# A four-layer network on eight cores: output products inside the attention blocks, a later wait for normalised tokens, feed forward weights loaded in the layer norm ahead

## The edit

The output products move into the attention block. Their weights are loaded at its start. For the wide attention three quarters of a head's sums are read back one step early (`load_early`), the last quarter when the last step is stored. The seven first heads are loaded from `normed` into the tiles of the projected queries during the last head, and the last divided head is laid beside them from SBUF, without DRAM. In the wide attention the products of the first six heads are made ahead of that, and the last two heads are added. VectorE then adds bias and tokens in one operation of 128 partitions for each of the 4 blocks of columns, and ScalarE writes the plain output for the feed forward. The layer norms ahead of the attentions no longer wait for the augmented tokens; TensorE waits for them ahead of the values. The narrow attention's second sum of halves goes in the middle of the values, in another bank. The feed forward weights are cleared and loaded in the block of ln_1.

```diff
+        if setup is not None and taug is not None:
+            augmented = setup.augmented
...
-                sp.wait_ge(augmented, 16 * HALVES * NB)
+                if setup is None:
+                    sp.wait_ge(augmented, 16 * HALVES * NB)
+        elif setup is not None:
+            @block.gpsimd
+            def _(pool):
+                setup.clear(pool)
+            @block.sync
+            def _(sp):
+                setup.load(sp)
...
+            pe.wait_ge(setup.augmented, 16 * N // ALL.block)
...
+                if own is not None and n == NCH // 2:
+                    pe.wait_ge(lo_done, NJ)
+                    own.add_halves(pe, 1, psJ[:, 0, :])
                 values(n)
-            if own is not None:
-
-                for k in range(2):
-                    pe.wait_ge(copied[k], len(range(k, NCH, 2)))
-                own.add_halves(pe, 1, ps[:, 0, :])
...
-                own.take(dve, 1, slices[1][1], ps[:, 0, :])
+                own.take(dve, 1, slices[1][1], psJ[:, 0, :])
...
+    T_EARLY = AFTER + 1 - NCH
+    PIECES = P // hd
+    SIDE_LOADS = PIECES if APART else 1
...
+        inner = HEADS * hd
+        K = min(inner, P)
+        G = inner // K
+        heads_out = [x.bitcast(F32) for x in (qk.hi[0][:], qk.lo[0][:])[0:G]]
+        FROM = (K - 2 * hd) if hd == COL else 0
+        w_o, b_o = sb("w_o", [K, G, C]), sb("b_o", [P, 1])
+        out_banks = [psS[:, 0, :], psS[:, 1, :], psS[:, 2, :], psM[:, 0, :]]
...
+            def load_piece(u, k):
+                sp.dma_start(sides[k::PIECES], bass.AP(part.tensor, u * P * NQ + PIECE * k,
+                                                       [[NQ, hd], [COL * NQ, SIDES], [1, PIECE]])).then_inc(back, 16)
+            def load_early(u):
+                stored_through(steps * (u + 1) - 2)
+                if u >= 1:
+                    sp.wait_ge(divided, u)
+                for k in range(PIECES - 1):
+                    load_piece(u, k)
             def load_back(u):
                 stored_through(steps * (u + 1) - 1)
-                if u >= 1:
-
-                    sp.wait_ge(divided, u)
-                sp.dma_start(sides[:], bass.AP(part.tensor, u * P * NQ, [[PIECE, P], [COL * NQ, SIDES], [1, PIECE]])
-                             ).then_inc(back, 16)
+                if APART:
+                    load_piece(u, PIECES - 1)
+                else:
+                    if u >= 1:
+                        sp.wait_ge(divided, u)
+                    sp.dma_start(sides[:], bass.AP(part.tensor, u * P * NQ, [[PIECE, P], [COL * NQ, SIDES], [1, PIECE]])
+                                 ).then_inc(back, 16)
...
+            def load_normed():
+                wait_layout(sp, HEADS - 1)
+                sp.wait_ge(normed_stored, 16 * (HEADS - 1))
+                for g in range(G):
+                    have = min(K, (HEADS - 1) * hd - K * g)
+                    sp.dma_start(heads_out[g][0:have, :], normed[K * g:K * g + have, :]).then_inc(normed_loaded, 16)
             def store_normed(u):
                 sp.wait_ge(divided, u + 1)
+                if u == HEADS - 1:
+                    sp.wait_ge(normed_loaded, 16 * G)
+                    sp.dma_start(heads_out[G - 1][K - hd:K, :].rearrange("d (k n) -> d k n", n=PIECE), whole[:]
+                                 ).then_inc(last_laid, 16)
+                    return
                 sp.dma_start(bass.AP(normed.tensor, u * hd * NQ, [[PIECE, P], [1, PIECE]]), whole[:]
                              ).then_inc(normed_stored, 16)
             PER_STORE = 16 * (1 + SIDES) if APART else 16
+            sp.dma_start(w_o[:], w_out.rearrange("(g k) c -> k g c", g=G)).then_inc(w_out_here, 16)
+            for b in range(HALVES):
+                sp.dma_start(b_o[rows(b), :], b_out).then_inc(w_out_here, 16)
...
-                for lag, do in ((T_LOAD, load_back), (T_REC, store_rec), (T_REC_BACK, load_rec), (T_NORMED, store_normed)):
-                    for u in head_at(n, lag):
+                for lag, do in ((T_EARLY, load_early), (T_LOAD, load_back), (T_REC, store_rec), (T_REC_BACK, load_rec),
+                                (T_NORMED, store_normed)):
+                    for u in head_at(n, lag) if do is not load_early or APART else ():
                         do(u)
-            sp.wait_ge(normed_stored, 16 * HEADS)
+                if HEADS - 2 in head_at(n, T_NORMED + 1):
+                    load_normed()
+            sp.wait_ge(last_laid, 16)
...
+            def add_heads(j, g, r, start, stop):
+                for b in range(HALVES):
+                    at = tk.n * b + tk.block * j
+                    mm = pe.matmul(out_banks[j][rows(b), 0:tk.block], w_o[r, g, :], heads_out[g][r, at:at + tk.block],
+                                   start=start, stop=stop, skip_group_check=True)
+                return mm
+            pe.wait_ge(exp_done, SLOTS)
+            pe.wait_ge(item_done, len(items))
+            pe.wait_ge(w_out_here, 16 * (1 + HALVES))
+            pe.wait_ge(normed_loaded, 16 * G)
+            for j in range(tk.blocks) if FROM else ():
+                for g in range(G):
+                    mm = add_heads(j, g, slice(0, K if g < G - 1 else FROM), g == 0, False)
+                mm.then_inc(most_added, 1)
+            pe.wait_ge(last_laid, 16)
+            if FROM:
+                pe.wait_ge(most_added, tk.blocks)
+            for j in range(tk.blocks):
+                add_heads(j, G - 1, slice(FROM, K), not FROM, True).then_inc(outputs_ready, 1)
...
+            for j in range(tk.blocks) if plain is not None else ():
+                act.wait_ge(outputs_done, j + 1)
+                act.activation(plain[:, tk.cols(j)], out_banks[j][:, 0:tk.block], ACT.Identity, bias=b_o[:]).then_inc(plain_done, 1)
...
-                    dve.wait_ge(back, 16 * (u + 1))
+                    dve.wait_ge(back, 16 * SIDE_LOADS * (u + 1))
...
-def attention_output(nc, core, tk, name, hd, normed, w_out, b_out, finish):
...
+            for j in range(tk.blocks):
+                dve.wait_ge(outputs_ready, j + 1)
+                dve.scalar_tensor_tensor(onto[:, tk.cols(j)], out_banks[j][:, 0:tk.block], b_o[:], onto[:, tk.cols(j)],
+                                         ALU.add, ALU.add).then_inc(outputs_done, 1)
...
+class FeedForwardWeights:
...
+    def clear(self, pool):
+        pool.memset(self.w1s[:], 0.0).then_inc(self.cleared, 1)
+        pool.wait_ge(self.cleared, 1)
+        pool.memset(self.wvs[:], 0.0).then_inc(self.cleared, 1)
+    def load(self, sp):
+        w1, wv, w2 = self.given
+        sp.dma_start(self.w2s[:], w2.rearrange("(f k) c -> k f c", f=self.F // P)).then_inc(self.here, 16)
+        sp.wait_ge(self.cleared, 2)
+        for b in range(HALVES):
+            sp.dma_start(self.w1s[rows(b), b, :], w1).then_inc(self.here, 16)
+            sp.dma_start(self.wvs[rows(b), b, :], wv).then_inc(self.here, 16)
+def gated_feed_forward(nc, core, tk, y, x1, weights):
...
-        @block.sync
-        def _(sp):
-            sp.wait_ge(cleared, 2)
-            for b in range(B):
-                sp.dma_start(w1s[rows(b), b, :], w1).then_inc(w_here, 16)
-                sp.dma_start(wvs[rows(b), b, :], wv).then_inc(w_here, 16)
-            sp.dma_start(w2s[:], w2.rearrange("(f k) c -> k f c", f=FH)).then_inc(w_here, 16)
-
-        @block.gpsimd
-        def _(pool):
-            pool.memset(w1s[:], 0.0).then_inc(cleared, 1)
-            pool.wait_ge(cleared, 1)
-            pool.memset(wvs[:], 0.0).then_inc(cleared, 1)
-
         @block.tensor
         def _(pe):
-            pe.wait_ge(w_here, 16 * (2 * B + 1))
+            pe.wait_ge(w_here, 16 * weights.LOADS)
...
+            plain = qk.hi[1][:, 0:tk.n].bitcast(F32) if with_plain else None
+            attention(nc, core, tk, name, hd, qk, 2 if tk is OWN else NB, V, *room, w_out, b_out, onto, plain)
+            return plain
...
+            Y = attend(own, "a2", 32, ALL, T2, d["a2_out"], d["a2_out_b"], T2, True)
+            X1 = own.enter_context(nc.sbuf_tensor("X1", [P, ALL.n], F32))
+            weights = FeedForwardWeights(nc, own, d["a2_w1"], d["a2_wv"], d["a2_w2"])
+            layer_norm(nc, core, ALL, "ln_1", T2, X1, gain=lg[:, 0:1], shift=lg[:, 1:2], setup=weights)
+            gated_feed_forward(nc, core, ALL, Y, X1, weights)
...
-        normed = attend("a3", 8, OWN, T3, ((T2, T3), (X2, X3)))
-
-        def to_x(dve, part, bias, j, b):
-            xb = X3[rows(b), OWN.cols(j)]
-            return dve.scalar_tensor_tensor(xb, part, bias[rows(b), :], xb, ALU.add, ALU.add)
-        attention_output(nc, core, OWN, "o3", 8, normed, d["a3_out"], d["a3_out_b"], to_x)
+        with ExitStack() as own:
+            attend(own, "a3", 8, OWN, T3, d["a3_out"], d["a3_out_b"], X3, False, ((T2, T3), (X2, X3)))
```

(56 more changed lines are left out.)

## What the kernel has to compute

```python
x = x + _L0_conv_ref(_gn(x), ...)             # 7 x 7 neighbourhood attention
x = _L1_conv_ref(x, ...)                      # triplet gates
t = _to_tokens(x)
t = t + _L2_attn_ref(_ln_t(t), ...)
t = t + _L2_ffn_ref(_ln_t(t), ...)            # mixture of experts
t = t + _L3_attn_ref(_ln_t(t), ...)
t = t + _L3_ffn_ref(_ln_t(t), ...)            # mixture of experts

def _L2_attn_ref(x, ...):                     # here x is the normalised t
    q, k, v = split(x @ w_qkv.T)
    o = softmax(q @ k.T * HD ** -0.5) @ v     # for each head
    y = o @ w_out.T + b_out
    x1 = _layernorm(y + x, ln1_g, ln1_b)
    ff = gelu(y @ w1.T) * (y @ wv.T)
    return _layernorm(ff @ w2.T + x1, ln2_g, ln2_b)

def _L3_attn_ref(x, ...):
    return (softmax(q @ k.T * D ** -0.5) @ v) @ proj_w.T + proj_b
```

## Baseline

| what | value |
|---|---|
| median of three runs | 2377.0 us |
| profiled execution, its own time | 2373.54 us |
| its span (slowest core) | 2371.8 us |
| cores | 2349.6 to 2371.8 us |
| granted TensorE clock, mean of a core | 0.911 to 0.924 |
| PE / DVE / ACT / POOL busy | 89% / 68% / 57% / 48% |
| last slots' matmul of the wide attention ends | about 1679.5 us |
| one transfer of normalised tokens into the augmented tile (98 KB), issue to landing | 2.2 us |
| narrow attention, the last head's store of `normed` issued | 2316.02 us |

### Profiler output for the unedited kernel

One profiled execution on the slowest core, in us unless ns is written; L12 is line 12 of the kernel. 1 busy time (PEld: TensorE's weight loads), 2 busy tenths in 40 slices (PEclk: granted clock), 3 DMA queues, 4 the chain that ended last, 5 costly groups with the idle time before them and its releaser, 6 DMA issues. The chain is left out here.

```text
span 2371.8 us, 46009 instructions; the slowest of 8 cores (2349.6 to 2371.8 us)
## 1 busy us (share of the span) xinstructions
PE 2101.6 (89%) x15641; PEld 1298.8 (55%) x15641; DVE 1609.4 (68%) x3989; ACT 1358.4 (57%) x3011; POOL 1140.1 (48%) x1039
## 2 busy tenths in 40 slices
PE   7799999559999999999999999999476998999984
PEld 3677777245555555555555555555144555555542
DVE  4687888367778777787877778785134664777742
ACT  2688888214665666666666666666122553466662
POOL 3112111012999999889999999999202002000000
PEclk9899999557999999999999999999675898799995
DMA  5222231112203121121212212010303001112101
GB/s 174 42 47 43 49 55 29 37 38 42 54 14 82 27 62 47 41 54 27 79 30 55 54 41 68 13 55 17 102 6 70 1 1 23 20 30 29 27 21 26
DMA packets 101009, 102.61 MB, mean 43 GB/s; under 512 B 71287, under 2 KB 89496, under 8 KB 97768
## 3 DMA queue, kind: packets, MB, share of 16 engines
q1 hardware_dynamic: 100776, 99.67, 18.5%
HBM read 44.37 MB, written 26.63 MB: 30 GB/s over the span
## 5 line engine op out<-in xcount | busy, mean ns | idle before, releaser
L1652 DVE TENSOR_REDUCE a_part_max<-a_psM 128x1 f32<-128x448 f32 (+1 forms) x1600 | 983.1, 671 | 300.5 <-PE a_psM L1518 299.8
L1625 ACT ACTIVATE a_prob<-a_psS 128x448 f32<-128x448 f32 (+1 forms) x1800 | 822.0, 542 | 365.2 <-PE a_psS L1532 360.4
L1532 PE MATMUL a_psS<-a_QS,a_KS 97*128 97x448 f32 (+1 forms) x1800 | 675.1, 392 | 11.2 <-DMA a_QS<-a_neg 7.2
L1518 PE MATMUL a_psM<-a_KS,a_QS 96*128 96x448 f32 (+1 forms) x1792 | 661.7, 391 | 19.1 <-DVE a_part_max L1652 13.3
L1426 POOL TENSOR_TENSOR a_sums<-a_sums,a_prob 128x448 f32<-128x448 f32 x448 | 522.2, 1166 | 64.3
L1426 POOL TENSOR_TENSOR a_sums<-a_prob 128x448 f32<-128x448 f32 x448 | 510.4, 1159 | 33.4 <-ACT a_prob L1625 33.3
L1532 PEld LDWEIGHTS a_psS<-a_QS,a_KS 97*128 97x128 f32 x1800 | 339.0, 190 | 269.4 <-ACT a_prob L1625 142.9
L1547 PE MATMUL a_psO<-a_prob,a_V 128*32 128x448 f32 (+1 forms) x3456 | 398.7, 543 | 0.0
L1518 PEld LDWEIGHTS a_psM<-a_KS,a_QS 96*128 96x128 f32 (+1 forms) x1792 | 335.8, 192 | 111.6 <-DVE a_part_max L1652 74.4
L525 ACT ACTIVATE na_S<-na_S,na_low 112x280 f32<-112x280 f32 x448 | 223.8, 525 | 41.7 <-DVE na_low L557 39.5
L459 PE MATMUL na_psT<-ident,na_S 112*100 112x112 f32 (+1 forms) x1344 | 202.3, 263 | 18.1 <-ACT na_probT L513 12.2
(11 more groups left out here) (281 smaller groups left out, 1888.9 us busy)
## 6 DMA issues: line engine op xcount, KB each, us to landing
scratch_a_part<-a_O SPq DMA_DIRECT2D x56, 224.0 KB
a_sides<-scratch_a_part SPq DMA_DIRECT2D x8, 1568.0 KB, 8.2
scratch_na_qk<-room SPq DMA_DIRECT2D x14, 448.0 KB, 2.6
na_QS<-scratch_na_qk SPq DMA_DIRECT2D x64, 98.0 KB
na_KS<-scratch_na_qk SPq DMA_DIRECT2D x64, 98.0 KB
a_KS<-a_k_hi SPq DMA_DIRECT2D x16, 392.0 KB
a_QS<-a_q_hi SPq DMA_DIRECT2D x16, 392.0 KB
scratch_a_den<-a_D SPq DMA_DIRECT2D x224, 1.8 KB
```

The lines of the kernel that those rows point to most:

```text
L1518: mm = pe.matmul(psM[0:QC, bank + i, 0:KB], QS[u % qk.bufs][SPLIT_ROWS, QC * c:QC * (c + 1)], KS[u % qk.bufs][SPLIT_ROWS, KB * kb:KB * (kb ...
L1532: pe.matmul(psS[:, n % RING, 0:TB], KS[u % qk.bufs][r, P * c:P * (c + 1)], QS[u % qk.bufs][r, TB * s:TB * (s + 1)], start=True, stop=True) ...
L1625: act.activation(prob[:, n % PROBS, :], psS[:, n % RING, 0:TB], ACT.Exp, scale=scale).then_inc(exp_done, 1)
L1652: dve.tensor_reduce(part_max[0:QC, seg[0] % 2, at:at + len(pairs)], psM[0:QC, bank:bank + len(pairs), 0:KB], AX.X, ALU.max).then_inc(item_ ...
```

## Forecast, written ahead of the run

The attentions' middles were taken as bound by their slots, block ends by chains of small steps. Terms 4.5 + 14.5 + 5.5 + 5.7 + 2 + 2 = 34 us, against perhaps 2 us of stall, gave 2344 us, range 2329 to 2358.

## On the chip

The edit saved 1.2% of the run time.

Four runs of the changed kernel took 2343.99 to 2349.06 us, median 2347.2 us. The ratio to the kernel before is 0.988, 95% interval 0.984 to 0.993: about 28 us faster, and under 2%. Runs in which the cores of one die ran at a lower clock and took longer are left out of every ratio here; the four runs of the kernel before, median 2440.6 us, hold two of them (2504.09 and 2511.92 us), those of the changed kernel none. In the profiled executions the span went from 2371.8 to 2345.3 us, 26.5 less on the slowest core, and 22.4 less as a mean of the eight cores.

The account below looks back on a forecast made before the run.

Parts of the forecast that it names:

- the one transfer that lays the last head into SBUF: End of the wide attention: priced at 2.4 us, from a store of 392 KB that landed in 2.4 us.
- Three quarters of a head's sums (the sides) read back one step early: Wide attention's tail: only a quarter of the 1568 KB remains for the end, so about 4.5 us go.
- Last head, products, add and barrier in the wide attention: From the last head's store to the next block's first matmul: 24.5 us become 9.7, a gain of about 14.5.
- Feed forward weights: Feed forward: TensorE waited 8.16 us for weights, a bare barrier costs about 2.5, so 5.5 us go.
- Narrow attention: Its end: 5 us off the 7.3 from last store to first product, 0.7 for one add replacing two; 5.7 together.
- The later wait for normalised tokens: Saves about 2 us ahead of the wide attention, nothing ahead of the narrow one, where GpSimd's clears hold the block.
- The second sum of halves earlier: Narrow attention's second sum of halves, moved into the middle of the values: saves about 2 us.
- The load of seven heads in one burst: Wide attention: 2744 KB, some 14 us, on the queue that carries the row maxima; perhaps 2 us of stall once.
- The way to a slower kernel: Early loads hold up SyncE, row maxima late in each of 8 heads: 80 us lost, 2423 us; slower had chance 0.03.

## Review

### Why the prediction was right in its mechanism and too high in its sum: one transfer priced too low

The main cause of the measured 28 us: at the ends of the two attentions all engines waited for a chain of transfers and short operations, and the change cut that chain. From the last copy of the denominators to the next layer norm the wide attention took 43.0 us and takes 28.4, the narrow one 21.0 and 15.6 (means of the cores). With the change in the attention blocks alone the kernel ran at 0.9934 of the time before, with everything else alone (feed forward weights loaded earlier, the later wait for tokens, the earlier sum of halves) at 0.9955.

The prediction added up 34 us, took off 2 for one stall and said 2344 us, where its own terms give 2345; measured were 2347.2. The step that failed is the price of the one transfer that lays the last head into SBUF: forecast 2.4 us, measured 5.4. Term by term:

- Three quarters of a head's sums (the sides) read back one step early: forecast 4.5 us. With the change the first sum of the denominators starts 6.7 us after their last copy, before 10.3: 3.6. With the sides in one load again the stretch grew by 3.3. Right in kind, about 1 us high.
- Last head, products, add and barrier in the wide attention: forecast 14.5, measured 10.7 (issue to first product 10.5 to 5.4, from there to ln_1 13.3 to 7.7). This is the term that was mis-sized most: "one transfer of 2.4 us into SBUF" took 5.4. The 2.4 us were those of a store of the same 392 KB from 128 partitions to DRAM; the new one ends on 32 partitions of SBUF. Laid on 128 partitions of SBUF it took 2.8 and the stretch was 2.6 us shorter. The rest of the term, 7.3 us for products, add, copy and barrier, came to 7.7. Another 0.7 us came from reading the 24.5 us before on the slowest core alone; the mean of the cores is 23.8. (The product at 1723.89 us, where that stretch ends, is the first of ln_1 and not of the block that follows the attention; the products of w_out begin at 1710.67.)
- Feed forward weights: forecast 5.5, measured 6.5 (24.7 to 18.2), and 6.0 of it without the attention part too (24.7 to 18.7). On the slowest core TensorE's idle time ahead of the first product fell from 8.16 to 2.14 us, where 2.5 had been put for a bare barrier.
- Narrow attention: forecast 5.7, measured 5.4. From the last transfer's issue to the first product 7.4 us became 2.5 (forecast 5 off), from there to the layer norm 3.6 became 3.2 (forecast 0.7 off).
- The later wait for normalised tokens: forecast 2 ahead of the wide attention and nothing ahead of the narrow one. Measured 1.7 in the layer norm, 0.5 of which the preparation took back, and nothing: the narrow one's layer norm took 15.10 us before and after, since GpSimd's clears end at 14.28 us and VectorE's last operation at 10.67.
- The second sum of halves earlier: forecast 2, measured 0.8.
- The load of seven heads in one burst: forecast 2 us of stall, measured 3.0 in the slots. TensorE waits 2.0 to 4.2 us for the row maxima (2.9 as a mean), once, on every core, and on six of them its granted clock was 0.50 for up to 7 us about the end of the wait; with the same 2744 KB in seven loads, 14 slots apart, both were gone and the slots 2.1 us shorter. The way to a slower kernel that the prediction named, late maxima in each head, did not come: with and without the early loads the slots took 1127.6 and 1127.4.

The Trainium skill, SBUF — State Buffer, section "Door 1: The DMA port swizzle", states that partitions 64 to 127 together lie on 8 of the 16 ports by which DMA reaches SBUF, the last 32 of them on the same 8, and gives some 27 GB/s for a port. By that an estimate for the 392 KB is 1.8 us on the last 32 partitions and 0.9 on all 128. The traces agree in the direction, but the difference measured here is 2.6 us, and the rate falls in the middle of the transfer, from over 300 GB/s to 72 to 143, while its packets, of the same 3136 bytes, go from 0.13 to as much as 0.50 us each; so the ports alone don't explain it, and what else does is open.

The measured terms sum to 25.2 us on the mean of the cores, against 22.4 less in the whole span. What was lost again is in stretches whose code is the same: 1.4 us before the wide attention's layer norm, a stretch that took from 499.6 to 510.6 us as a mean in the seven profiled executions with one and the same code, and 2.2 in the layer norm ahead of the first mixture, told below.

### What to carry to other kernels

A block's end is worth looking at as a chain: here what was taken out of it came off the time nearly one for one (25.2 us by the terms, 22.4 in the span). The middle of the same block hid the early loads of the sides and seven loads of 392 KB, but not 2744 KB at once ahead of small, urgent transfers on the same queue. Split such a bulk load and space it. Price a transfer by one with the same number of partitions at both ends, not by one with the same bytes: that was the 3 us by which this sum erred most.

### What the runs showed of the hardware

- A 392 KB transfer from 128 partitions of SBUF took 5.30 to 5.41 us to the first product behind it when it landed on 32 partitions, and 2.75 to 2.78 us when it landed on 128, with 128 packets of 3136 bytes in both cases (up to 0.50 us a packet against under 0.15).
- A few small transfers (3 of 0.5 KB) issued 4 us behind 2744 KB from the same queue reached TensorE 11 us after their issue; between 600 and 1580 us of the same profile such a transfer landed after 2.1 us (median).
- Behind a wait of 2.0 to 4.2 us in the middle of busy slots TensorE's granted clock was 0.50 (1.2 GHz) for up to 7 us on six of the 8 cores; matmuls of 448 columns took 0.57 us in it and 0.37 outside it. With the wait gone the clock did not fall there.
- In the layer norm ahead of the first mixture four cores of the kernel before had the higher level of TensorE's clock for its first part and took 34.8 to 35.8 us; the other four, and all eight in each run with a change, were at the lower level (1.2 GHz, 0.50) and took 39.7. The first 10 us of it on core 1 (window, us, busy times, then PEclk, DMA share, GB/s), before:

```profile
1787.00:1797.00 10.00, 9.81 (x92) 7.23 (x94) 4.04 (x10) 2.85 (x8) 4.65 (x3) 0.84 0.91 173
```

and after:

```profile
1773.00:1783.00 10.00, 9.72 (x40) 6.65 (x41) 2.65 (x6) 2.12 (x5) 4.65 (x3) 0.50 0.89 159
```

  This gave back 2.2 us of the mean. It came with either part of the change alone; why the clock is lower there was not tried.
